# One group of scan inputs moved to GpSimd, two pieces' exponentials moved ahead on ScalarE

## The chip, the cores and the metric

The kernel runs on one core of a Trainium2 chip. The metric is the device time of one execution in microseconds. Names of engines in the profile: PE is TensorE, DVE is VectorE, ACT is ScalarE, POOL is GpSimd, SP is SyncE.

## The reference

The input is 16 sequences of 512 tokens with 128 channels. Each goes through attention, a mixture of eight experts, a state-space layer and the same mixture again, each added to its input. Only the state-space layer matters here. It solves a fixed point by nine evaluations of one step, from y = 0:

```python
def _selective_scan(u, delta, A, Bm, Cm, D):
    def step(h, inp):
        dt_t, u_t, b_t, c_t = inp
        h = jnp.exp(dt_t[:, :, None] * A) * h + (dt_t * u_t)[:, :, None] * b_t[:, None, :]
        y = jnp.einsum('bdn,bn->bd', h, c_t) + D * u_t
        return (h, y)
...
def fp_step(y_prev):
    x_tilde = (x - y_prev) @ W_mix.T + y_prev
    bc = _shift1(y_prev) @ W_bc.T
    Bt = bc_normalize(B0 + bc[..., :D_STATE])
    Ct = bc_normalize(C0 + bc[..., D_STATE:])
    y = _selective_scan(x_tilde, delta, A, Bt, Ct, D)
    return layer_norm(y)
```

There are 256 inner channels and 16 states for each, so one scan has 4096 recurrences over 512 tokens. The step size delta does not depend on y, so exp(delta A) is made once for a sequence and kept.

## The kernel before

All engines run one program each, written out by hand, with semaphores between them; the order of the work on an engine is the order of the code. An outer loop runs over the 16 sequences. For each, attention and the mixture come first, then `ssm_inputs` makes what the state-space layer needs, then come 18 units: a unit is one evaluation of the step on half of the tokens (256). The first of them, `first_unit` on each engine, differs from the others (`scan_unit`), because y is zero and because the exponentials have yet to be made.

A unit has 16 pieces. A piece (m, j) is a group m of four states (`NM` = 4 groups) with two of the eight blocks of 32 channels (`NCB` = 8, j from 0 to 3). It passes through five engines:

- A **fill** makes `scan_in[:, m]`, the product of `du` (delta times u) and the normalised B, tokens on partitions, for all four states of the group and both token blocks. In the first unit before the change VectorE fills groups 0, 1 and 2 (two instructions of 128x1024 each, in `ssm_inputs`), ScalarE fills group 3 (eight instructions of 128x256 with a scale, by its helper `fill`).
- TensorE turns a piece of `scan_in` into PSUM (`scan_input`), four transposes.
- ScalarE makes the **exponentials** of a piece in `da`, two instructions of 128x512, from delta repeated over partitions by TensorE (`repeat_delta`, blocks numbered 0 to 7, each used by all four groups).
- VectorE **scans** the piece: `tensor_tensor_scan` over `da` in SBUF and the turned input in PSUM. Ahead of every second piece it cuts the recurrence between blocks by a memset of `da`, which waits for the exponentials of both pieces.
- POOL multiplies the scanned states by C (`product`, 128x512), and TensorE sums the products over the states (`first_sum`, `sum_states`).

C reaches the products through `crep`: TensorE repeats it into PSUM (`repeat_c`) and ScalarE copies it. `FIRST` is the order of the pieces in the first unit: the four groups with j = 0 (pieces 0 to 3), the four with j = 1, then group by group. `repeat_delta` for blocks 4 and 5 stands on TensorE behind the transposes of pieces 3 and 4, for blocks 6 and 7 behind those of piece 7; the waits for scans keep the PSUM banks free. The next unit's first transposes stand on TensorE behind the last `first_sum`, which waits for POOL's product of piece 13.

Signals count the fills: `filled` for VectorE's groups, `filled_a` for ScalarE's. TensorE waits for them ahead of the transposes of pieces 0 to 3. `du_done` and `bc_normed` say that du and the normalised B and C are there; `dl_rep`, `c_rep` and `c_copied` belong to the repeats of delta and C and to C's copy.

Of the kernel before, what the change touches and what calls it, by code (L numbers as in the profile page):

```python
# [14 lines left out]
P = 128  # L15
# [3 lines left out]
ALU = mybir.AluOpType  # L19
# [101 lines left out]
def hybrid_kernel(nc, t, out):  # L121

    with ExitStack() as ctx:
# [5 lines left out]
        def signal(name, before=0, turn=0, behind=0, unit=1):  # L129
            s = Signal(ctx.enter_context(nc.semaphore(name)), before, turn, behind, unit)  # L130
            sems.append((name, s))
            return s
# [224 lines left out]
        skip_done = signal("skip_done", *front)  # L357
        c_rep = signal("c_rep", *front)
        c_copied = signal("c_copied", *front)
        filled = signal("filled", NM, 2 * NM, NM - 1)  # L360
        filled_a = signal("filled_a", 1)
        scan = (1, 2, 1)
        b_done = signal("b_done", *(NP * n for n in scan))
        scanned = signal("scanned", *(NP * n for n in scan))
# [162 lines left out]
        def _(eng):  # L527
# [233 lines left out]
            def first_unit(at):  # L761

                for p, (m, j) in enumerate(FIRST):
                    if p == 2:
                        eng.wait_ge(c_copied.sem, c_copied.count(at, 1))
                        keep_busy(12, 3)
                    if m == NM - 1:
                        eng.wait_ge(filled_a.sem, filled_a.count(at, 1))
                    else:
                        eng.wait_ge(filled.sem, filled.count(at, m + 1))  # L770
                    if p == NP - 1:
                        eng.wait_ge(da_ready.sem, da_ready.count(at, NP))
                    elif p >= 3:
                        eng.wait_ge(scanned.sem, scanned.count(at, p - 2))
                    scan_input(at, m, j, FIRST_BANK[p])
                    if p == 2:
                        keep_busy(4, 3)
                    for k, behind in enumerate(FIRST_REP_AT):
                        if p == behind:
                            eng.wait_ge(da_ready.sem, da_ready.count(at, NM * ((NK + k) // 2 - 1)))  # L780
                            repeat_delta(at, NK + k)
                    if p == NP - 2:
                        eng.wait_ge(da_ready.sem, da_ready.count(at, NP - 1))
                        repeat_c(at, 1, 6, (0, 1))
                    if p in FIRST_SUM_AT:
                        first_sum(at, FIRST_SUM_AT.index(p))
                repeat_c(at, 1, 6, (2, 3))
                first_sum(at, 4)
# [239 lines left out]
        def _(eng):  # L1028
# [83 lines left out]
            def ssm_inputs(at):  # L1112
                root(at, n_ssm)
                eng.activation(exp_one[:], one[:], ACT.Exp)
                copy_turned(at, n_ssm, xnT[:], bank(4))
                eng.wait_ge(dl_done.sem, dl_done.count(at, 1))

                eng.activation(sp[1], ps[:, 5:7, :].rearrange("p h t -> p (h t)"), ACT.Abs
                               ).then_inc(dl_abs.sem, dl_abs.up(at))
                eng.wait_ge(dl_abs.sem, dl_abs.count(at, 1))  # L1120
                eng.activation(sp[1], sp[1], ACT.Exp, scale=-1.0).then_inc(dl_exp.sem, dl_exp.up(at))
                eng.wait_ge(dl_exp.sem, dl_exp.count(at, 1))
                eng.activation(delta[:].rearrange("p b c -> p (b c)"), sp[1], ACT.Identity, bias=one[:], scale=-0.5
                               ).then_inc(dl_slope.sem, dl_slope.up(at))
                eng.activation(sp[3], sp[1], ACT.Ln, bias=one[:]).then_inc(dl_ln.sem, dl_ln.up(at))
                eng.wait_ge(bc_done.sem, bc_done.count(at, 1))
                eng.activation(bcq[:].rearrange("p b k n -> p (b k n)"), ps[:, 7, 0:TB * 2 * NS],
                               ACT.Square).then_inc(sq_done.sem, sq_done.up(at))
                eng.wait_ge(xmix_done.sem, xmix_done.count(at, 1))
                eng.activation(x_mixed[:].rearrange("p b c -> p (b c)"),  # L1130
                               ps[:, 0:2, :].rearrange("p k c -> p (k c)"), ACT.Copy
                               ).then_inc(x_mixed_a.sem, x_mixed_a.up(at))
                eng.activation(x_bc[:].rearrange("p b c -> p (b c)"), ps[:, 7, 0:P], ACT.Copy)
                eng.wait_ge(ss_done.sem, ss_done.count(at, 1))
                eng.activation(nrm_bank, ss[:], ACT.Sqrt).then_inc(nrm_done.sem, nrm_done.up(at))
                eng.activation(exp_one[:], one[:], ACT.Exp)
                eng.wait_ge(du_done.sem, du_done.count(at, 1))
                eng.wait_ge(bc_normed.sem, bc_normed.count(at, 1))
                fill(at, 0, NM - 1, 0)
                fill(at, 0, NM - 1, 1).then_inc(filled_a.sem, filled_a.up(at))  # L1140
                eng.wait_ge(c_rep.sem, c_rep.count(at, 1))
                eng.activation(crep[:, 0].rearrange("p m t -> p (m t)"),
                               ps[:, 2:4, :].rearrange("p k c -> p (k c)"), ACT.Copy
                               ).then_inc(c_copied.sem, c_copied.up(at))
                for p, (m, j) in enumerate(FIRST):
                    for cb in (2 * j, 2 * j + 1):
                        eng.wait_ge(dl_rep.sem, dl_rep.count(at, cb + 1))
                        g = NCB * m + cb
                        ins = eng.activation(da[:, :, g, :], bank(REP_BANK[cb % 4]).rearrange(
                            "p (f t) -> p f t", f=2), ACT.Exp,  # L1150
                                             scale=decay[:, g:g + 1])
                    ins.then_inc(da_ready.sem, da_ready.up(at))
# [140 lines left out]
        def _(eng):  # L1293
# [246 lines left out]
            def ssm_inputs(at):  # L1540
# [30 lines left out]
                normalise_bc(at, 1, bcn[:].rearrange("p f b k n -> p (f b k) n"), TB)  # L1571
                eng.wait_ge(bc_normed.sem, bc_normed.count(at, 1))
                eng.wait_ge(du_done.sem, du_done.count(at, 1))
                for m in range(NM - 1):
                    for tb in range(HB):
                        ins = eng.tensor_tensor(
                            scan_in[:, m, tb],
                            du[:, 0, tb, :].rearrange("p (e o c) -> p e o c", o=1, c=GC
                                                      ).broadcast_to([P, NCB, NK, GC]),
                            bcn[:, 0, tb, 0, NK * m:NK * (m + 1)].rearrange(  # L1580
                                "p (o k u) -> p o k u", o=1, u=1).broadcast_to([P, NCB, NK, GC]),
                            ALU.mult)
                    ins.then_inc(filled.sem, filled.up(at))
# [171 lines left out]
        def _(eng):  # L1755
# [7 lines left out]

            def first_unit(at):

                eng.wait_ge(stored.sem, stored.count(at, 1))
                for p, (m, j) in enumerate(FIRST):
                    eng.wait_ge(scanned.sem, scanned.count(at, p + 1))
# [104 lines left out]
```

## Time and profile before

| what | us |
|---|---|
| median of 3 runs (10100.03 to 10102.26) | 10101.19 |
| the profiled execution | 10101.61 |
| its span, first to last instruction | 10099.7 |

The profile is of one execution. Its timeline gives the start and duration of instructions of one engine, merged where they follow each other, with the idle time ahead of them and what ended it. The chain of waits follows the end back from instruction to what released it. The view by stages gives each engine's busy time and TensorE's granted clock in given stretches. All starts are counted from the first instruction. The first sequence's fills begin at 194.95, the second's at 822.27.

### The profile page before, as it was taken

To read this page: it belongs to the slowest core of one execution; us is meant where nothing else is said; L and a number is where in the kernel's file an instruction comes from. 1 tells how busy PE (TensorE), PEld (TensorE's weight loads), DVE (VectorE), ACT (ScalarE), POOL (GpSimd) and SP (SyncE) were. 2 spreads that over 40 slices of the span, in tenths; PEclk is the share of its full clock that TensorE was granted. 3 is DMA by queue.
4 is the path that set the end of the run, shared out by engine and by line. 5 is a ranking of instruction groups with operands and counts; after the bars stand their busy time and mean duration, and the time that the engine had idled before them with its cause. 6 is when DMAs were issued, how large, how long until landed. Compare 5 with 4: busy or idle time off the path is not lost.

```text
span 10099.7 us, 255551 instructions
## 1 busy us (share of the span) xinstructions
PE 9181.0 (91%) x86850; PEld 6301.0 (62%) x86850; DVE 8669.9 (86%) x16662; ACT 7113.6 (70%) x14939; POOL 6109.7 (60%) x4900
## 2 busy tenths in 40 slices
PE   7999899998999989999899999999989999999998
PEld 4656656566565665656656566565665656656566
DVE  6988979789797897979979799797997979979798
ACT  5867768677686776857768577685776858668586
POOL 1946829368293782937729377292773927739286
PEclk9999999999999999999999999999999999999999
DMA  1010000100001000010000000000000000000000
GB/s 40 1 21 1 2 20 0 21 1 5 17 0 21 1 5 17 0 21 1 5 17 0 21 1 7 15 0 21 1 10 12 0 21 1 14 8 0 21 1 3
DMA packets 690803, 95.34 MB, mean 9 GB/s; under 512 B 633594, under 2 KB 684989, under 8 KB 685245
## 3 DMA queue, kind: packets, MB, share of 16 engines
q1 hardware_dynamic: 690237, 88.00, 6.6%
q8 instruction: 330, 5.41, 0.2%
q14 instruction: 236, 1.93, 0.1%
HBM read 60.26 MB, written 25.22 MB: 8 GB/s over the span
## 4 chain that ended last, share of the span: by engine, by line
PE 33%; DVE 28%; issue 16%; ACT 10%; POOL 9%; DMA 2%; DVEq 2%; POOLq 0%; SPq 0%; ACTq 0%
DVE work L1672 10%; DVE work L1662 9%; POOL work L1791 9%; ACT scan_in L1177 5%; PE ps L687 5%; PE ps L677 4%; PE ps L672 4%; PE ps L900 3%; PE ps L890 3%; PE ps L594 2%; PE ps L606 2%; PE ps L571 2%; DMA hend<-work 2%; ACT yscT L1210 1%; DVE du L1627 1%
## 5 line engine op out<-in xcount | busy, mean ns | idle before, releaser
L1791 POOL TENSOR_TENSOR work<-work,crep 128x512 f32<-128x512 f32 x4608 | 5758.0, 1275 | 3921.5 <-DVE work L1611 3429.7
L1177 ACT ACTIVATE scan_in<-du,bcn 128x256 f32<-128x256 f32 x8832 | 3692.1, 499 | 33.2 <-DVE bcn L1593 3.1
L1672 DVE TENSOR_TENSOR_SCAN work<-da,hend,ps 128x256 f32<-128x256 f32 x4608 | 3026.1, 726 | 30.6 <-PE ps L900 22.0
L900 PE MATMUL ps<-w_ident,scan_in 128*128 128x128 f32 x18432 | 2480.0, 278 | 375.1 <-ACT scan_in L1177 243.8
L900 PEld LDWEIGHTS ps<-w_ident,scan_in 128*128 128x128 f32 x18432 | 2011.4, 142 | 998.0 <-issue 394.2
L1662 DVE TENSOR_TENSOR_SCAN work<-da,ps 128x512 f32<-128x512 f32 x2048 | 2353.7, 1201 | 53.5 <-issue 24.7
L890 PE MATMUL ps<-work,w_sel 128*32 128x256 f32 x17792 | 1377.8, 391 | 164.3 <-POOL work L1791 163.8
L1098 ACT ACTIVATE work<-ps,w_gate_b 128x512 f32<-128x512 f32 x512 | 351.4, 686 | 830.1 <-PE ps L672 801.7
L890 PEld LDWEIGHTS ps<-work,w_sel 128*32 128x32 f32 x17792 | 356.5, 108 | 644.6 <-POOL work L1791 385.6
L1064 ACT ACTIVATE da<-ps 128x512 f32<-128x512 f32 x1024 | 583.3, 598 | 144.0 <-PE ps L594 127.0
L1410 DVE TENSOR_REDUCE smax<-ps 128x1 f32<-128x512 f32 x1024 | 635.6, 683 | 52.3 <-PE ps L571 50.9
L1502 DVE SCALAR_TENSOR_TENSOR work<-ps,w_up_b,work 128x512 f32<-128x512 f32 x512 | 379.5, 749 | 317.6 <-PE ps L677 302.6
L1161 ACT ACTIVATE u_sb<-ps 128x512 f32<-128x512 f32 x256 | 152.9, 597 | 608.4 <-DVE du L1627 608.4
L853 PE MATMUL ps<-w_ident,bcn 128*32 128x128 f32 x18432 | 568.1, 275 | 0.0
L853 PEld LDWEIGHTS ps<-w_ident,bcn 128*32 128x32 f32 x18432 | 505.6, 111 | 87.5 <-ACT u_sb L1161 59.8
L672 PE MATMUL ps<-xnT,gate_w 128*128 128x512 f32 x1024 | 550.4, 620 | 0.0
L677 PE MATMUL ps<-xnT,up_w 128*128 128x512 f32 x1024 | 538.7, 608 | 11.5 <-DVE work L1502 11.5
L687 PEld LDWEIGHTS ps<-down_w,work 128*128 128x128 f32 x4096 | 488.8, 192 | 87.9 <-issue 78.1
L687 PE MATMUL ps<-down_w,work 128*128 128x128 f32 x4096 | 496.9, 276 | 0.0
L834 PE MATMUL ps<-mix_y,yT 128*128 128x256 f32 x2048 | 484.5, 380 | 0.0
L1511 DVE SCALAR_TENSOR_TENSOR work<-ps,rt,work 128x128 f32<-128x128 f32 x960 | 269.9, 344 | 196.4 <-PE ps L687 196.4
L571 PE MATMUL ps<-da 96*128 96x512 bf16 x1024 | 387.5, 384 | 23.2 <-DMA da<-parts_d 15.6
(201 smaller groups left out, 11707.2 us busy)
## 6 DMA issues: line engine op xcount, KB each, us to landing
da<-parts_d SPq DMA_DIRECT2D x192, 192.0 KB
hend<-work SPq DMA_DIRECT2D x2304, 1.0 KB, 1.8
parts_d<-scan_in SPq DMA_DIRECT2D x80, 256.0 KB, 2.2
da<-pad_d SPq DMA_DIRECT2D x32, 208.0 KB
da<-pad_d SPq DMA_DIRECT2D x32, 192.0 KB
x_in<-in_x SPq DMA_DIRECT2D x17, 256.0 KB, 2.8
out<-work SPq DMA_DIRECT2D x16, 256.0 KB
gate_w<-in_gate_w SPq DMA_DIRECT2D x1, 1024.0 KB, 5.2
```

The costliest lines, as they stand in the source:

```text
L571: mm = eng.matmul(bank(u % 3), q[:, qb * P:(qb + 1) * P], k, start=True, stop=True)
L672: mm = eng.matmul(bank(u % 2), gate_w[:, e, f * P:(f + 1) * P], xnT[:], start=True, stop=True)
L677: mm = eng.matmul(bank(2 + u % 2), up_w[:, e, f * P:(f + 1) * P], xnT[:], start=True, stop=True)
L687: mm = eng.matmul(blocks(6 + e % 2)[:, tb, :], hid[:, e % 2, f, tb * P:(tb + 1) * P], down_w[:, e, f, :], start=(tb == 0 and f == 0), stop ...
L853: mm = eng.matmul(ps[GC * k:GC * (k + 1), bank + m // 2, c:c + P], bcn[:, hf, tb, 1, n:n + 1].broadcast_to([P, GC]), ident[:], start=(m % ...
L890: mm = eng.matmul(ps[GC * q:GC * (q + 1), 3, j % 2 * TH:(j % 2 + 1) * TH], w["sel"][:], prod[:, p % PROD, q % 2 * TH:(q % 2 + 1) * TH], st ...
L900: mm = eng.transpose(ps[:, bank, c:c + P], scan_in[:, m, tb, 2 * j + s].rearrange("p k c -> p (k c)"), ident[:])
L1177: ins = eng.activation(scan_in[:, m, tb, :, k, :], du[:, hf, tb, :].rearrange("p (e c) -> p e c", c=GC), ACT.Copy, scale=bcn[:, hf, tb, 0, ...
L1410: eng.tensor_reduce(smax[:, h % 2, qb:qb + 1], bank(u % 3), AX, ALU.max).then_inc(maxed.sem, maxed.up(at))
L1662: eng.tensor_tensor_scan(hst[:, p % NHID, :], da[:, 0, 2 * p:2 * p + 2, :].rearrange("p s t -> p (s t)"), bank(RING[p % 4]), 0.0, ALU.mult ...
L1672: ins = eng.tensor_tensor_scan(hst[:, p % NHID, half], da[:, 1, 2 * p + s, :], ps[:, RING[p % 4], half], hend[:, 2 * p + s:2 * p + s + 1], ...
L1791: eng.tensor_tensor(prod[:, to, :].rearrange("p (s t) -> p s t", s=2), hst[:, p % NHID, :].rearrange("p (s t) -> p s t", s=2), crep[:, hf, ...
```

## The change

POOL gets the fill of group 2 (`NM - 2`) in the first unit, two instructions of 128x1024 ahead of its products, with the same operands that VectorE had, and a signal of its own, `filled_p`, for which TensorE waits ahead of piece 2. VectorE fills groups 0 and 1 alone. ScalarE makes the exponentials of pieces 0 and 1 first, then copies C, then fills group 3, then makes the other exponentials.

```diff
@@ -357,8 +357,9 @@
         skip_done = signal("skip_done", *front)
         c_rep = signal("c_rep", *front)
         c_copied = signal("c_copied", *front)
-        filled = signal("filled", NM, 2 * NM, NM - 1)
+        filled = signal("filled", NM - 1, 2 * NM, NM - 1)
         filled_a = signal("filled_a", 1)
+        filled_p = signal("filled_p", 1)
         scan = (1, 2, 1)
         b_done = signal("b_done", *(NP * n for n in scan))
         scanned = signal("scanned", *(NP * n for n in scan))
@@ -766,6 +767,8 @@
                         keep_busy(12, 3)
                     if m == NM - 1:
                         eng.wait_ge(filled_a.sem, filled_a.count(at, 1))
+                    elif m == NM - 2:
+                        eng.wait_ge(filled_p.sem, filled_p.count(at, 1))
                     else:
                         eng.wait_ge(filled.sem, filled.count(at, m + 1))
                     if p == NP - 1:
@@ -1134,15 +1137,16 @@
                 eng.wait_ge(ss_done.sem, ss_done.count(at, 1))
                 eng.activation(nrm_bank, ss[:], ACT.Sqrt).then_inc(nrm_done.sem, nrm_done.up(at))
                 eng.activation(exp_one[:], one[:], ACT.Exp)
-                eng.wait_ge(du_done.sem, du_done.count(at, 1))
-                eng.wait_ge(bc_normed.sem, bc_normed.count(at, 1))
-                fill(at, 0, NM - 1, 0)
-                fill(at, 0, NM - 1, 1).then_inc(filled_a.sem, filled_a.up(at))
-                eng.wait_ge(c_rep.sem, c_rep.count(at, 1))
-                eng.activation(crep[:, 0].rearrange("p m t -> p (m t)"),
-                               ps[:, 2:4, :].rearrange("p k c -> p (k c)"), ACT.Copy
-                               ).then_inc(c_copied.sem, c_copied.up(at))
                 for p, (m, j) in enumerate(FIRST):
+                    if p == 2:
+                        eng.wait_ge(c_rep.sem, c_rep.count(at, 1))
+                        eng.activation(crep[:, 0].rearrange("p m t -> p (m t)"),
+                                       ps[:, 2:4, :].rearrange("p k c -> p (k c)"), ACT.Copy
+                                       ).then_inc(c_copied.sem, c_copied.up(at))
+                        eng.wait_ge(du_done.sem, du_done.count(at, 1))
+                        eng.wait_ge(bc_normed.sem, bc_normed.count(at, 1))
+                        fill(at, 0, NM - 1, 0)
+                        fill(at, 0, NM - 1, 1).then_inc(filled_a.sem, filled_a.up(at))
                     for cb in (2 * j, 2 * j + 1):
                         eng.wait_ge(dl_rep.sem, dl_rep.count(at, cb + 1))
                         g = NCB * m + cb
@@ -1571,7 +1575,7 @@
                 normalise_bc(at, 1, bcn[:].rearrange("p f b k n -> p (f b k) n"), TB)
                 eng.wait_ge(bc_normed.sem, bc_normed.count(at, 1))
                 eng.wait_ge(du_done.sem, du_done.count(at, 1))
-                for m in range(NM - 1):
+                for m in range(NM - 2):
                     for tb in range(HB):
                         ins = eng.tensor_tensor(
                             scan_in[:, m, tb],
@@ -1763,6 +1767,17 @@
 
             def first_unit(at):
 
+                eng.wait_ge(du_done.sem, du_done.count(at, 1))
+                eng.wait_ge(bc_normed.sem, bc_normed.count(at, 1))
+                for tb in range(HB):
+                    ins = eng.tensor_tensor(
+                        scan_in[:, NM - 2, tb],
+                        du[:, 0, tb, :].rearrange("p (e o c) -> p e o c", o=1, c=GC
+                                                  ).broadcast_to([P, NCB, NK, GC]),
+                        bcn[:, 0, tb, 0, NK * (NM - 2):NK * (NM - 1)].rearrange(
+                            "p (o k u) -> p o k u", o=1, u=1).broadcast_to([P, NCB, NK, GC]),
+                        ALU.mult)
+                ins.then_inc(filled_p.sem, filled_p.up(at))
                 eng.wait_ge(stored.sem, stored.count(at, 1))
                 for p, (m, j) in enumerate(FIRST):
                     eng.wait_ge(scanned.sem, scanned.count(at, p + 1))
```

Rows of ScalarE's program in `ssm_inputs`, from the load of the table for exponentials on; L1177 is `fill`, L1142 the copy of C, L1149 the exponentials. Before:

```order
L1136 ACT_TABLE_LOAD
L1136 ACTIVATE exp_one<-one 128x1
L1177 ACTIVATE scan_in<-du,bcn 128x8x32 [waits bc_normed,du_done]
L1177 ACTIVATE scan_in<-du,bcn 128x8x32 x7
...
L1142 ACTIVATE crep<-ps 128x1024 [waits c_rep]
...
L1149 ACTIVATE da<-ps,decay 128x2x256 [waits dl_rep]
...
L1149 ACTIVATE da<-ps,decay 128x2x256 [waits dl_rep] x7
```

And with the change, where these are L1181, L1143 and L1153:

```order
L1139 ACT_TABLE_LOAD
L1139 ACTIVATE exp_one<-one 128x1
...
L1153 ACTIVATE da<-ps,decay 128x2x256 [waits dl_rep]
...
L1153 ACTIVATE da<-ps,decay 128x2x256 [waits dl_rep] x3
...
L1143 ACTIVATE crep<-ps 128x1024 [waits c_rep]
L1181 ACTIVATE scan_in<-du,bcn 128x8x32 [waits bc_normed,du_done]
L1181 ACTIVATE scan_in<-du,bcn 128x8x32 x7
L1153 ACTIVATE da<-ps,decay 128x2x256 [waits dl_rep] x4
```

Four exponentials and the copy of C now stand ahead of the fill, whose wait for `bc_normed` and `du_done` has moved behind the wait for `c_rep`.

Rows of POOL's program at the start of `first_unit`; L1791 and L1806 are the products. Before:

```order
L1768 ISA [waits stored]
L1770 ISA [waits scanned]
...
L1791 TENSOR_TENSOR work<-work,crep 128x512 [waits c_copied]
...
L1791 TENSOR_TENSOR work<-work,crep 128x512 [waits scanned]
```

And with the change, where L1773 is the new fill:

```order
L1773 TENSOR_TENSOR scan_in<-du,bcn 128x1024 [waits bc_normed,du_done]
L1773 TENSOR_TENSOR scan_in<-du,bcn 128x1024
...
L1783 ISA [waits stored]
L1785 ISA [waits scanned]
L1806 TENSOR_TENSOR work<-work,crep 128x512 [waits c_copied]
...
L1806 TENSOR_TENSOR work<-work,crep 128x512 [waits scanned]
```

The two fills stand ahead of the wait for the first scan.

## Rows read from the trace of the kernel before

**Rows 1.** The page, part 4: chain that ended last, shares of the span by engine.

```profile
PE 33%; DVE 28%; issue 16%; ACT 10%; POOL 9%; DMA 2%; DVEq 2%; POOLq 0%; SPq 0%; ACTq 0%
```

**Rows 2.** Timeline, VectorE, first sequence: start, us, instruction, [idle before, releaser].

```profile
194.95 6.90 DVE L1576 TENSOR_TENSOR scan_in<-du,bcn 128x1024 f32<-128x1024 f32 x6
201.80 0.06 DVE L1605 MEMSET da<- 128x2 f32 x1
202.01 2.33 DVE L1611 TENSOR_TENSOR_SCAN work<-da,ps 128x512 f32<-128x512 f32 x2
204.29 0.06 DVE L1605 MEMSET da<- 128x2 f32 x1
...
223.72 5.22 DVE L1672 TENSOR_TENSOR_SCAN work<-da,hend,ps 128x256 f32<-128x256 f32 x8 [1.26 <-PE ps L900]
```

**Rows 3.** Timeline, POOL, first products of the first and of the second sequence.

```profile
203.48 10.04 POOL L1791 TENSOR_TENSOR work<-work,crep 128x512 f32<-128x512 f32 x8 [203.03 <-DVE work L1611]
...
214.72 9.89 POOL L1791 TENSOR_TENSOR work<-work,crep 128x512 f32<-128x512 f32 x8
...
830.96 10.04 POOL L1791 TENSOR_TENSOR work<-work,crep 128x512 f32<-128x512 f32 x8 [214.88 <-DVE work L1611]
```

**Rows 4.** Chain of waits, end of the first unit: start, us, what.

```profile
220.86 1.29 POOL work L1791
222.20 0.64 PE ps L796 x8
```

**Rows 5.** Timeline, ScalarE, first sequence.

```profile
194.60 0.20 ACT L1136 ACTIVATE exp_one<-one 128x1 f32<-128x1 f32 x1
195.01 3.31 ACT L1177 ACTIVATE scan_in<-du,bcn 128x256 f32<-128x256 f32 x8 [0.21 <-DVE bcn L1593]
...
199.13 10.47 ACT L1149 ACTIVATE da<-ps,decay 128x512 f32<-128x512 f32 x18
...
211.01 7.62 ACT L1149 ACTIVATE da<-ps,decay 128x512 f32<-128x512 f32 x13 [0.19 <-PE ps L755]
```

**Rows 6.** Stages, fills' first 2 us (sequences 1, 2, 16): engines' busy us (x), PEclk, DMA.

```profile
194.90:196.90 2.00, 2.00 (x80) 1.93 (x76) 1.97 (x3) 1.89 (x5) 0.00 (x0) 1.00 0.04 8
822.30:824.30 2.00, 2.00 (x44) 2.00 (x40) 2.00 (x2) 1.97 (x5) 0.00 (x0) 0.50 0.03 8
9612.10:9614.10 2.00, 2.00 (x52) 2.00 (x48) 1.97 (x3) 1.89 (x6) 0.00 (x0) 0.62 0.06 12
```

**Rows 7.** Timeline, ScalarE, second sequence.

```profile
825.90 1.02 ACT L1142 ACTIVATE crep<-ps 128x1024 f32<-128x1024 f32 x1 [0.27 <-PE ps L853]
826.83 10.50 ACT L1149 ACTIVATE da<-ps,decay 128x512 f32<-128x512 f32 x18
```

**Rows 8.** Timeline, TensorE, delta's repeats and C's, first and second sequence.

```profile
193.16 1.95 PE L755 MATMUL ps<-w_ident,delta 128*32 128x128 f32 x64 [2.28 <-DVE delta L1565]
...
820.48 3.31 PE L755 MATMUL ps<-w_ident,delta 128*32 128x128 f32 x64 [2.27 <-DVE delta L1565]
823.50 2.35 PE L853 MATMUL ps<-w_ident,bcn 128*32 128x128 f32 x64
```

**Rows 9.** Groups by shape, POOL: shapes xcount | busy us, mean ns | idle before.

```profile
L1791 POOL TENSOR_TENSOR work<-work,crep 128x512 f32<-128x512 f32 x4608 | 5758.0, 1275 | 3921.5 <-DVE work L1611 3429.7 <-DVE work L1672 264.1 <-DVE work L1662 147.7
```

**Rows 10.** Groups by shape, VectorE.

```profile
L1576 DVE TENSOR_TENSOR scan_in<-du,bcn 128x1024 f32<-128x1024 f32 x96 | 110.4, 1220 | 0.5
...
L1694 DVE TENSOR_TENSOR work<-work,yT 128x512 f32<-128x512 f32 x32 | 22.2, 693 | 77.5 <-ACT work L1251 76.2
...
L1565 DVE TENSOR_TENSOR delta<-scan_in 128x1024 f32<-128x1024 f32 x16 | 19.5, 1216 | 0.0
```

**Rows 11.** Timeline, VectorE, second sequence.

```profile
829.31 0.06 DVE L1605 MEMSET da<- 128x2 f32 x1
829.50 2.33 DVE L1611 TENSOR_TENSOR_SCAN work<-da,ps 128x512 f32<-128x512 f32 x2
...
831.98 2.33 DVE L1611 TENSOR_TENSOR_SCAN work<-da,ps 128x512 f32<-128x512 f32 x2
```

## Prediction

> **What bounds the kernel now.** I read the page first: the chain that ended last is shared between PE (33%), DVE (28%), ACT (10%) and POOL (9%) [rows 1], so no one engine's busy share says what this change is worth. It touches one stretch, the start of the first unit, which runs once for each of the 16 sequences. I read that stretch in the chain of waits and then engine by engine in the timeline.
>
> In the first sequence VectorE writes all six fills from 194.95 to 201.85 and only then cuts and scans: piece 0's scan starts at 202.01 [rows 2]. POOL's first product starts at 203.48, a quarter of a microsecond after that scan ended, and from there POOL has no gap: eight products in 10.04 us, a skip product, eight more in 9.89 us [rows 3]. The chain of this stretch ends in POOL's product at 220.86 and the sum on TensorE at 222.20 [rows 4], with the transposes of the next unit behind it; VectorE sits 1.26 us idle for these and starts the next unit at 223.72 [rows 2]. So a microsecond by which POOL's row of products starts earlier or later is a microsecond of the sequence, until another engine takes over. ScalarE is nearly as tight: its 32 exponentials run from 199.13 to 218.63 [rows 5], and a pair of pieces takes them 2.33 us (4 at 0.57 us, 10.47 us for 18) where VectorE takes 2.48 us from one memset to the next [rows 2].
>
> The other sequences are not all like the first. The view by stages over the first two microseconds of the fills has TensorE's granted clock at 1.00 in sequences 1 and 11, at 0.62 in the last, and at 0.50 to 0.55 in the other 13, as in the second [rows 6]; that is 1.2 against 2.4 GHz. I count the last with the first two. In the 13, delta's first repeat takes 3.31 us for 64 matmuls where it took 1.95 us, and C's copy has to wait for TensorE until 825.90 [rows 7, 8].
>
> **The change part by part.**
>
> *VectorE loses two fills.* Six take 6.90 us, the last being 1.22 us long, so they start (6.90 − 1.22) / 5 = 1.136 us apart [rows 2]. Two fewer are −2.27 us of VectorE, on the path.
>
> *POOL gains two fills of 128x1024.* Every tensor product of POOL in the trace is 128x512 and takes 1.275 us [rows 9]. Bounds: 1.28 us if size cost nothing, 2.5 us if it all goes by elements (10.04 / 8 = 1.255 us for each 512 [rows 3]). I take 2.5 us, since the nearest rows of size, VectorE's products of 512 and of 1024 elements, take 693 and 1220 ns [rows 10]: most of it goes by elements. The broadcast pattern should add nothing: VectorE's plain sum of the same size takes 1216 ns [rows 10]. Together 5.0 us, in an engine that has been idle for 214.88 us before its first product of the second sequence [rows 3], so there is room; behind these fills stand only the products.
>
> *Do the two engines' fills run beside each other?* This decides the sign, and no row shows it. POOL's products run beside VectorE's scans without loss: a scan has one operand in SBUF and one in PSUM (da, ps), and pairs of them take the same 2.33 us before and after POOL's start at 203.48 [rows 2, 3]. VectorE's instructions with both operands in SBUF (the fills and what makes delta and du ahead of them) stand where POOL is at x0 [rows 3, 6], in each of the 16 sequences. So the bounds are: side by side at their own prices, or one after the other at the sum of both. I take the second. The rows of scans are the nearest in time, but they differ in just the point asked, where the second operand lies, and so they cannot speak for the first bound.
>
> The Trainium skill, "SBUF — State Buffer", section "Who interferes with whom", says that a VectorE instruction with two SBUF inputs contends with a GpSimd instruction that reads SBUF, that whichever issued first holds the shared port for the whole instruction, and that the other fully blocks. No row here shows it; by it the sum is that of the forecast or of the first rival, without it that of the second or third.
>
> *Order, if one excludes the other.* VectorE's first fill follows the normalised B and C on its own engine; POOL needs a wake-up (0.25 us from the end of scan 0, 202.01 + 1.22, to its product at 203.48 [rows 2, 3]) and comes second. When the first fill ends POOL has been waiting and takes its turn, then VectorE, and so on. VectorE's last fill then ends at 194.95 + 4 × 1.136 + 0.08 + 5.0 = 204.57, against 201.85: +2.7 us. Handing over is taken at nothing (0.25 us each at most, 1 us in all).
>
> *ScalarE.* Its order was fill (3.31 us), copy of C (1.0), exponentials. Now: four exponentials, copy, fill, the other 28. With the full clock the repeats of delta are there (193.16 to 195.1 [rows 8]), nothing is idle in between, and the fifth exponential starts where it did, about 201.3. With half the clock the second repeat ends only at 823.8 [rows 8]; ScalarE waits about 1 us for it, does three exponentials, then meets the copy at 825.90 as before. Behind the copy there was 2.27 us of work ahead of the fifth exponential (826.83 to 829.10) and is now a fill of 3.2 us: 0.9 us late. Pieces 2 and 3 then have their exponentials at 832.45 instead of 831.55. Under the forecast that is hidden, since VectorE comes to piece 2 only at about 834.5; without exclusion it is what is late next.
>
> *TensorE.* At piece 2 its queue now waits for POOL's fill, at piece 3 for ScalarE's, which ends 3 us later (201.4). Behind piece 3 stand the repeats of delta for blocks 4 and 5. In the forecast POOL's second fill ends near 202.2 and scan 0 near 205.9, so neither is last. SP's queue is untouched: it follows the scans.
>
> **The sum.** With the full clock (3 sequences) piece 0's scan goes from 202.01 to 204.7, +2.7 us. With half the clock (13) six fills from 822.27 would have ended at 829.17, and VectorE was held by the exponentials until 829.31 [rows 11]; fills that end at 831.87 move its scan from 829.50 to 832.05, +2.55 us. POOL's first product, and its row without gaps, moves by as much, and so does the next unit. 3 × 2.7 + 13 × 2.55 = 41 us on the profiled execution's 10101.61 us (span 10099.7): 10143 us. The median of the runs is 0.4 us under the profiled execution, so the same number holds for it. Where POOL's fill is 10% cheaper this is 8 us less; with 0.15 us for each hand-over it is 10 us more: its own range is 10134 to 10153.
>
> **Rivals.**
> *VectorE keeps its turn until its four fills are done, POOL starts then.* POOL's fills end at 199.6 + 5.0 = 204.6, the first product starts there instead of 203.48, +1.1 us. Piece 2's transposes come at 204.6 and shift the queue behind them (two repeats, pieces 4 and 5), another 0.1 to 0.5 us. 16 × 1.3 = 21 us: 10123. For it: VectorE's fills overlap by 0.08 us, the next is always there before the last is done. It lies on the bound of 0.2% (20 us), about what a measurement of this kernel can tell from no change.
> *Side by side, the exponentials decide.* POOL is done near 200.2, scans start at 199.7. Full clock: piece 2 waits for its exponentials (203.7) and starts at 203.95 instead of 204.49; POOL's row gains 0.55 us. Half clock: piece 2 starts at 832.65 instead of 831.98 [rows 11], POOL's third product at 834.1 instead of 833.43: +0.65 us. 13 × 0.65 − 3 × 0.55 = +7 us: 10109. For it: the scans beside products.
> *Side by side, and TensorE at full clock in this stretch.* The one that ends not slower: 16 × −0.55 = −9 us, 10093. It decides from the point where delta's second repeat is done before ScalarE's table load ends (195.1 against 194.8 [rows 5, 8]); against it, 13 of 16 sequences have the lower clock there, and nothing ahead of it moves.
> *POOL's fill is far dearer than its products.* From 3.85 us each it delays piece 2 even side by side; at 5 us each, exclusion gives 16 × 5 more, beyond the range.
>
> **How the numbers follow.** Alternating 0.42, VectorE first 0.22, side by side 0.24, the same with full clock 0.07, dear fills 0.05. The likeliest is 10143. The range, 10098 to 10153, takes in both forms of exclusion and the side-by-side case, and leaves out the full clock and the dear fills. Slower by over 0.2% are the alternating case, the dear fills and 0.13 of VectorE first: 0.60. Within 0.2% are the rest of that, side by side and the full clock: 0.38. Over 0.2% faster has no mechanism here, 0.02.
>
> **What would show it.** Right: VectorE's fills or POOL's lengthened or with gaps between them, the last of VectorE's four ending near 204.5 after the first began at 194.95, POOL's first product near 206.2, no wait for exponentials at piece 2. VectorE's four ending at 199.6 with POOL's at 204.6 is the first rival; both done by 200.2 and a wait for ScalarE ahead of piece 2 is the second. A POOL fill of 1.3 or 4 us, or POOL's row of products with gaps, would make the prediction wrong in size.

## The result, and the profile after

The changed kernel takes 10127.57 us (median of 11 runs, 10123.28 to 10129.44), beside 10102.11 us for the kernel before (11 runs, 10098.38 to 10105.98). The ratio is 1.0025, with a 95% interval from 1.0016 to 1.0034: 25 us slower, clear of the noise. The forecast was 10143, its range 10098 to 10153. The sign and the taking of turns were right; the size was 16 us off. The first rival, VectorE first, had 10123: by the time alone it is nearer than the forecast, and only the trace parts the two.

The page of the kernel after, the line of part 1 with the engines' busy time, and the line of part 4 with the chain by engine:

```profile
PE 9188.3 (91%) x86850; PEld 6320.8 (62%) x86850; DVE 8701.2 (86%) x16630; ACT 7115.1 (70%) x14939; POOL 6201.5 (61%) x4932
...
PE 33%; DVE 28%; issue 16%; POOL 10%; ACT 9%; DVEq 2%; DMA 1%; POOLq 0%; SPq 0%; ACTq 0%
```

The shares of the chain have hardly moved against [rows 1], so the page does not say where 25 us come from. What is odd stands in part 1: VectorE issues 32 instructions fewer than before, yet is busy for longer (8701.2 against 8669.9 us on the page of before). The groups by shape show where 18 of these 31 us are, in VectorE's fills (128.4 against 110.4 us [rows 10]). VectorE's and POOL's fills of the kernel after (instructions | busy us, mean ns | idle before):

```profile
L1580 DVE TENSOR_TENSOR scan_in<-du,bcn 128x1024 f32<-128x1024 f32 x64 | 128.4, 2065 | 0.5
...
L1773 POOL TENSOR_TENSOR scan_in<-du,bcn 128x1024 f32<-128x1024 f32 x32 | 91.2, 2868 | 3276.9 <-DVE bcn L1597 3276.9
```

A fill of VectorE that took 1220 ns [rows 10] now takes 2065 ns in the mean. One by one, in the timeline of the first sequence, VectorE's four and POOL's two:

```profile
194.68 1.22 DVE L1580 TENSOR_TENSOR scan_in<-du,bcn 128x1024 f32<-128x1024 f32 x1
195.82 2.92 DVE L1580 TENSOR_TENSOR scan_in<-du,bcn 128x1024 f32<-128x1024 f32 x1
198.66 2.91 DVE L1580 TENSOR_TENSOR scan_in<-du,bcn 128x1024 f32<-128x1024 f32 x1
201.49 1.21 DVE L1580 TENSOR_TENSOR scan_in<-du,bcn 128x1024 f32<-128x1024 f32 x1
...
194.80 2.86 POOL L1773 TENSOR_TENSOR scan_in<-du,bcn 128x1024 f32<-128x1024 f32 x1 [194.34 <-DVE bcn L1597]
197.62 2.87 POOL L1773 TENSOR_TENSOR scan_in<-du,bcn 128x1024 f32<-128x1024 f32 x1
```

Put the ends in order: VectorE 195.90, POOL 197.66, VectorE 198.74, POOL 200.49, VectorE 201.57, VectorE 202.70. They are turns, one instruction each; the time that an instruction is blocked is shown inside its own duration. POOL's turn takes 1.76 us, VectorE's 1.08, and VectorE's four end 8.03 us after they began, where six took 6.90 [rows 2]. Behind them, VectorE's and POOL's timelines:

```profile
202.66 0.06 DVE L1609 MEMSET da<- 128x2 f32 x1
202.86 2.33 DVE L1615 TENSOR_TENSOR_SCAN work<-da,ps 128x512 f32<-128x512 f32 x2
205.15 0.06 DVE L1609 MEMSET da<- 128x2 f32 x1
206.69 2.33 DVE L1615 TENSOR_TENSOR_SCAN work<-da,ps 128x512 f32<-128x512 f32 x2 [1.48 <-PE ps L903]
...
226.43 5.21 DVE L1676 TENSOR_TENSOR_SCAN work<-da,hend,ps 128x256 f32<-128x256 f32 x8 [1.26 <-PE ps L903]
...
204.25 2.51 POOL L1806 TENSOR_TENSOR work<-work,crep 128x512 f32<-128x512 f32 x2 [3.76 <-DVE work L1615]
207.99 2.52 POOL L1806 TENSOR_TENSOR work<-work,crep 128x512 f32<-128x512 f32 x2 [1.23 <-DVE work L1615]
210.74 1.27 POOL L1806 TENSOR_TENSOR work<-work,crep 128x512 f32<-128x512 f32 x1 [0.23 <-DVE work L1615]
```

Counted from the first fill, piece 0's scan starts at 8.18 instead of 7.06 us [rows 2], 1.1 us later. But piece 2's starts at 12.01 instead of 9.54 (204.49 in the prediction), and the second unit at 31.75 instead of 28.77 [rows 2]. So more than half of the delay arises behind piece 0, where VectorE waits 1.48 us for TensorE (0.88 to 1.67 us in each of the 16 sequences, none before), and POOL's row of products, without a gap before [rows 3], has gaps. TensorE's timeline at that place:

```profile
199.94 0.66 PE L903 MATMUL ps<-w_ident,scan_in 128*128 128x128 f32 x4
202.76 0.66 PE L903 MATMUL ps<-w_ident,scan_in 128*128 128x128 f32 x4 [2.17 <-DVE scan_in L1580]
203.25 2.54 PE L532 MATMUL ps<-w_ident 128*128 128x128 f32 x12
205.59 1.06 PE L903 MATMUL ps<-w_ident,scan_in 128*128 128x128 f32 x4
```

and its granted clock there, first in the view by stages of the kernel after, then in that of the kernel before (busy us of PE, PEld, DVE, ACT, POOL with their counts, then PEclk):

```profile
201.50:203.50 2.00, 0.74 (x7) 0.74 (x8) 1.85 (x4) 2.00 (x5) 0.00 (x0) 0.99 0.00 0
203.50:205.50 2.00, 2.00 (x12) 2.00 (x11) 1.71 (x3) 2.00 (x5) 1.25 (x2) 0.50 0.05 8
```

```profile
201.50:203.50 2.00, 1.42 (x11) 1.07 (x11) 1.85 (x4) 2.00 (x5) 0.02 (x1) 1.00 0.03 8
203.50:205.50 2.00, 2.00 (x44) 1.46 (x42) 1.87 (x3) 2.00 (x5) 2.00 (x2) 1.00 0.07 1
```

Piece 1's transposes wait for VectorE's last fill. In TensorE's program twelve matmuls of unused work (`keep_busy(12, 3)`, fillers) stand between pieces 1 and 2. Before, they ran in TensorE's idle time, ahead of its wait for group 2; in the timeline of the kernel before:

```profile
200.13 1.47 PE L531 MATMUL ps<-w_ident 128*128 128x128 f32 x12
```

Now they come behind the wait, TensorE has stood still for 2.17 us, the granted clock is 0.50 of full (1.2 GHz) where it was 1.00 (2.4 GHz), and they take 2.54 us. Piece 2 comes behind them.

### The profile page after: what moved, and what is told of

It is laid out like the page before. It is cut to its first block, busy times and chain, and to the rows that moved or that the text cites. A ratio compares the mean times of both kernels' runs of the same rounds, so it can differ in the third digit from the quotient of the medians.

```text
span 10123.8 us, 255568 instructions
## 1 busy us (share of the span) xinstructions
PE 9188.3 (91%) x86850; PEld 6320.8 (62%) x86850; DVE 8701.2 (86%) x16630; ACT 7115.1 (70%) x14939; POOL 6201.5 (61%) x4932
## 4 chain that ended last, share of the span: by engine, by line
PE 33%; DVE 28%; issue 16%; POOL 10%; ACT 9%; DVEq 2%; DMA 1%; POOLq 0%; SPq 0%; ACTq 0%
POOL work L1806 10%; DVE work L1676 10%; DVE work L1666 9%; PE ps L688 5%; PE ps L678 4%; PE ps L673 4%; ACT scan_in L1181 4%; PE ps L903 4%; PE ps L893 3%; PE ps L595 2%; PE ps L607 2%; PE ps L572 2%; ACT yscT L1214 1%; DVE stats L1307 1%; DMA hend<-work 1%
## 5 line engine op out<-in xcount | busy, mean ns | idle before, releaser
L1806 POOL TENSOR_TENSOR work<-work,crep 128x512 f32<-128x512 f32 x4608 | 5759.4, 1275 | 576.9 <-DVE work L1676 276.2
L1181 ACT ACTIVATE scan_in<-du,bcn 128x256 f32<-128x256 f32 x8832 | 3692.1, 499 | 29.9
L1773 POOL TENSOR_TENSOR scan_in<-du,bcn 128x1024 f32<-128x1024 f32 x32 | 91.2, 2868 | 3276.9 <-DVE bcn L1597 3276.9
```

Of the source, the lines that this page charges most:

```text
L1181: ins = eng.activation(scan_in[:, m, tb, :, k, :], du[:, hf, tb, :].rearrange("p (e c) -> p e c", c=GC), ACT.Copy, scale=bcn[:, hf, tb, 0, ...
L1806: eng.tensor_tensor(prod[:, to, :].rearrange("p (s t) -> p s t", s=2), hst[:, p % NHID, :].rearrange("p (s t) -> p s t", s=2), crep[:, hf, ...
```

## The experiments

Times are medians in us, beside the kernel before as measured together with each run. "Unit 2" is the time from the end of the normalised B and C to the second unit's first scan, "sequence" the time from one such end to the next, both means of the first 15 sequences, worked out from starts and ends in the trace.

| run | us | before | ratio, 95% | unit 2 | sequence |
|---|---|---|---|---|---|
| before | 10102.11 | | | 28.96 | 627.81 |
| after | 10127.57 | 10102.11 | 1.0025 [1.0016, 1.0034] | 31.77 | 629.25 |
| act_only | 10102.86 | 10101.85 | 1.0002 [0.9993, 1.0011] | 29.48 | 627.89 |
| pool_only | 10132.00 | 10101.85 | 1.0029 [1.0018, 1.0040] | 31.78 | 629.62 |
| pool_writes | 10103.60 | 10101.85 | 1.0002 [0.9993, 1.0011] | 29.66 | 627.89 |
| pool_behind | 10101.82 | 10101.85 | 1.0000 [0.9991, 1.0009] | 29.60 | 627.83 |
| fillers_first | 10105.64 | 10101.51 | 1.0004 [0.9995, 1.0013] | 30.00 | 627.82 |
| no_fillers | 10110.92 | 10101.51 | 1.0008 [0.9999, 1.0018] | 30.39 | 628.28 |
| late_unit | 10094.01 | 10101.51 | 0.9993 [0.9984, 1.0002] | 29.42 | 627.33 |
| skip_early | 10083.51 | 10101.51 | 0.9981 [0.9972, 0.9990] | 28.21 | 626.17 |
| late_scans | 10158.88 | 10101.57 | 1.0056 [1.0043, 1.0070] | 32.97 | 631.32 |
| late_scans_half | 10109.29 | 10101.57 | 1.0009 [1.0000, 1.0018] | 30.18 | 628.19 |
| late_scans_2 | 10134.45 | 10102.35 | 1.0032 [1.0020, 1.0044] | 31.74 | 629.89 |

**ScalarE's part alone** (act_only): the changed kernel with POOL's fill taken out and all three groups on VectorE again.

```diff
...
-                for m in range(NM - 2):
+                for m in range(NM - 1):
...
-                ins.then_inc(filled_p.sem, filled_p.up(at))
```

> ScalarE's part alone: exponentials of pieces 0 and 1 ahead of C's copy and of its fill; VectorE fills all three groups again, POOL none. Theory (the loss comes from VectorE's and POOL's fills taking turns): VectorE's six fills take 6.9 us again, scan 0 starts 7.1 to 7.3 us after the first fill, and only the fifth exponential comes later where TensorE has the lower clock, 0.6 us a sequence: 10102 to 10112 us. Rival (the new order on ScalarE is the main cost): most of the 25 us stays, 10120 us or more.

No difference from before. VectorE's timeline in the first sequence shows a wait of the kind that the side-by-side rival named, piece 2 held by its exponentials:

```profile
202.67 2.33 DVE L1612 TENSOR_TENSOR_SCAN work<-da,ps 128x512 f32<-128x512 f32 x2
205.82 0.06 DVE L1606 MEMSET da<- 128x2 f32 x1 [0.83 <-ACT da L1150]
```

Unit 2 comes half a microsecond later, and the sequences are as long as before.

**POOL's part alone** (pool_only): ScalarE's old order of fill, copy, exponentials.

```diff
...
+                fill(at, 0, NM - 1, 0)
+                fill(at, 0, NM - 1, 1).then_inc(filled_a.sem, filled_a.up(at))
...
                 for p, (m, j) in enumerate(FIRST):
-                    if p == 2:
...
```

> POOL's part alone: POOL fills group 2, ScalarE keeps its order of before. Theory (turns): VectorE's four fills take 8.0 us with two of them near 2.9 us, and the time is that of the whole change, 10122 to 10131 us. Rival (ScalarE's order is the main cost): the same four fills, but 10110 us or less.

The whole loss is here, a microsecond above what was expected; VectorE's fills take 2066 ns in the mean, POOL's 2868, as in the changed kernel. ScalarE's order is not its cause.

**POOL writes and does not read** (pool_writes): POOL sets group 2 to zero by memset, behind one tiny product that keeps its waits; the input of group 2 in the first unit is left out.

```diff
...
+                eng.tensor_tensor(held[:, 32:34], du[:, 0, 0, 0:2], du[:, 0, 1, 0:2], ALU.mult)
                 for tb in range(HB):
-                    ins = eng.tensor_tensor(
...
+                    ins = eng.memset(scan_in[:, NM - 2, tb], 0.0)
```

> As changed, but POOL writes zeros into group 2 by two memsets of 128x1024 behind one tiny product that carries the waits, so POOL reads next to nothing; the input of group 2 in the first unit is left out. Theory (the two engines exclude each other in reading SBUF): VectorE's four fills take 4.6 us, none over 1.3 us, scan 0 about 5 us after the first fill, piece 2 held by exponentials at 9 to 10 us; 10090 to 10112 us. Rival (writing, or POOL at work as such, excludes too): fills of 2 us or more stay, 10115 us or more.

VectorE's and POOL's timelines of this kernel:

```profile
194.73 4.63 DVE L1580 TENSOR_TENSOR scan_in<-du,bcn 128x1024 f32<-128x1024 f32 x4
...
194.85 1.16 POOL L1772 TENSOR_TENSOR held<-du 128x2 f32<-128x2 f32 x1 [194.40 <-DVE bcn L1597]
195.95 1.84 POOL L1774 MEMSET scan_in<- 128x1024 f32 x2
```

VectorE's four fills take 4.63 us, 1220 ns each, with 1.84 us of POOL's memsets beside them. The tiny product, whose start falls into VectorE's first fill, is shown with 1.16 us and ends at 196.01, just after that fill (195.95); VectorE loses nothing measurable to it. So it is POOL's reading beside VectorE's fills that excludes, not its writing, nor its being at work.

**POOL after VectorE** (pool_behind): POOL waits until VectorE's four fills are done.

```diff
                 eng.wait_ge(bc_normed.sem, bc_normed.count(at, 1))
+                eng.wait_ge(filled.sem, filled.count(at, NM - 2))
```

> As changed, but POOL's two fills wait until VectorE's four are done, so they run beside scans with one operand in PSUM. It prices POOL's fill by itself. Theory (turns; in them a POOL fill held 1.8 us net of the 2.86 us it shows): VectorE's fills 1.22 us, POOL's about 1.8 us each, done 8.3 us after the first fill, first product there or at 8.5; 10098 to 10113 us. Rival (a POOL fill takes 2.5 us or more by itself, and VectorE only stretched it a little): done at 9.7 us or later, products late by 1 us, 10118 us or more.

The loss is gone. POOL's timeline gives the price of a fill by itself, once VectorE only scans (which takes 2.33 us a pair, as ever):

```profile
201.14 1.89 POOL L1774 TENSOR_TENSOR scan_in<-du,bcn 128x1024 f32<-128x1024 f32 x1
```

That is 1.89 us, where 2.5 were forecast.

**The fillers ahead of piece 1** (fillers_first): the turns stay, only TensorE's order changes.

```diff
-                    if p == 2:
+                    if p == 1:
                         eng.wait_ge(c_copied.sem, c_copied.count(at, 1))
```

> As changed, but TensorE's twelve filler matmuls, with their wait for C's copy, stand ahead of piece 1 instead of ahead of piece 2. VectorE's and POOL's turns stay as they are. Theory (half of the loss is TensorE's order: piece 1 waits for VectorE's last fill, and the fillers and piece 2 come behind it at the lower clock): piece 2's scan starts near 10.7 us after the first fill instead of 12.0, unit 2 about 1.3 us or more earlier than with the change; 10102 to 10118 us. Rival (only the turns on VectorE count): unit 2 within 0.4 us of the change's 31.78, 10120 us or more.

VectorE's timeline of this kernel, in which the fills end 8.03 us after they began, as in the changed kernel:

```profile
202.59 2.33 DVE L1615 TENSOR_TENSOR_SCAN work<-da,ps 128x512 f32<-128x512 f32 x2
204.87 0.06 DVE L1609 MEMSET da<- 128x2 f32 x1
205.07 2.33 DVE L1615 TENSOR_TENSOR_SCAN work<-da,ps 128x512 f32<-128x512 f32 x2
```

Piece 0's scan is as late (8.18 us behind the first fill), but piece 2 follows without a wait, and about 21 of the 25 us are gone (4.1 us remain, within the noise: the interval takes in 1). With this order unit 2 is still 1.04 us late, and no sequence is longer for it in the mean. So the turns cost little by themselves; for most of the loss the fillers behind the wait are needed too.

**No fillers** (no_fillers): the same twelve matmuls left out.

```diff
                         eng.wait_ge(c_copied.sem, c_copied.count(at, 1))
-                        keep_busy(12, 3)
```

> As changed, without the twelve filler matmuls ahead of piece 2 (filler work that no result uses). It parts order from clock. If the order alone counts: piece 2's scan near 10.7 us after the first fill, as with the fillers moved, and as fast or faster. If the lower clock counts too: the clock still falls while TensorE waits for piece 1, and what comes behind pays for it; unit 2 later than with the fillers moved, by 0.3 us or more.

Piece 2's scan is as early as in fillers_first, but the granted clock falls all the same, and delta's next repeats are late for it. TensorE's timeline at piece 1's transposes, and the view by stages over two microseconds from 0.6 us behind the start of piece 0's scan, of this kernel and then of fillers_first:

```profile
202.94 1.97 PE L902 MATMUL ps<-w_ident,scan_in 128*128 128x128 f32 x8 [3.31 <-DVE scan_in L1579]
...
203.70:205.70 2.00, 2.00 (x11) 2.00 (x10) 1.87 (x4) 2.00 (x5) 1.27 (x2) 0.50 0.05 8
```

```profile
202.49 1.09 PE L903 MATMUL ps<-w_ident,scan_in 128*128 128x128 f32 x8 [2.00 <-DVE scan_in L1580]
...
203.20:205.20 2.00, 2.00 (x40) 1.75 (x42) 1.87 (x4) 2.00 (x5) 1.22 (x1) 1.00 0.00 0
```

TensorE stood still for 3.31 us in the first and for 2.00 us in the second. Unit 2 parts the shares: 31.77 us with the fillers behind the wait, 30.39 without them, 30.00 with them ahead of it. So 1.38 us come with the fillers, which take 2.54 us at the lower clock and 1.47 at the full one, and 0.39 us with the lower clock of the work behind. About 5 us separate the two medians (10110.92 and 10105.64, measured together), with overlapping intervals, so the times do not show the second share.

**A delay between the units** (late_unit): 68 memsets of 128x1 on VectorE ahead of unit 2, into columns that nothing reads, on the kernel before.

```diff
...
                 hold(eng)
+                for k in range(68):
+                    eng.memset(held[:, 32 + k:33 + k], 0.0)
```

> The kernel before, with 68 small memsets on VectorE between the first unit and the second, some 4 us of which 1.3 us fill VectorE's wait there: the second unit starts about 2.8 us later, as with the change, and nothing else is touched. Theory (some of a delay comes back later in the sequence, because the stretches of lower clock fall elsewhere): the sequence gets longer by 1.2 to 2.0 us, 10120 to 10134 us. Rival (a delay at this point is paid in full, and the change saves 1.2 us a sequence elsewhere): 10141 to 10150 us.

A miss: the 68 memsets took 1.33 us together, 20 ns each, so that unit 2 came only 0.5 us later. It says nothing of a delay of 2.8 us. The sequences of its trace are 0.5 us shorter than before, and its time is not clear of the noise.

**Delays ahead of the first scan** (late_scans, late_scans_half, late_scans_2): 143, 72 and 102 such memsets on the kernel before.

```diff
...
             def first_unit(at):
+                for k in range(143):
+                    eng.memset(held[:, 32 + k:33 + k], 0.0)
```

> The kernel before, with 143 small memsets on VectorE (about 20 ns each, measured) between its last fill and its first scan: all scans and products of the first unit start 2.8 us later, as with the change, and no order or operand is touched. Theory (a delay of the first unit is partly given back in the rest of the sequence, whatever caused it): unit 2 starts 2.8 us or a little more later, the rest of the sequence is 1.0 to 1.6 us shorter, 10118 to 10132 us. Rival (a delay is paid in full, and the change itself saves time elsewhere): 10143 to 10150 us.

> The same with 72 memsets, 1.4 us. Theory: unit 2 starts about 1.4 us later, more than half of it is given back, 10102 to 10114 us. Rival (paid in full): 10122 to 10128 us.

VectorE's timeline of late_scans, whose delay came out at 3.75 us (203.56 to 207.31), with a gap of issue after 92 memsets:

```profile
203.56 1.99 DVE L1601 MEMSET held<- 128x1 f32 x92
205.87 1.47 DVE L1601 MEMSET held<- 128x1 f32 x51 [0.32 <-issue]
```

Unit 2 is 4.0 us later and each sequence 3.5 us longer: nearly the full price, outside of both expectations. With the half, unit 2 is 1.2 us later and a sequence 0.4 us longer, inside the theory's range. A third size was set so that unit 2 is as late as in the changed kernel:

> The same with 102 memsets, some 2.6 us (the 143 gave 3.6 us, the 72 gave 1.4 us), so that unit 2 starts as late as with the change, 2.4 to 3.0 us. Theory (how much comes back later depends on how late the first unit ends, not on what made it late): the sequence is 1.1 to 1.9 us longer, 10119 to 10132 us. Rival (the change itself saves time later in the sequence): 2.2 us or more longer, 10137 us or more.

Unit 2 at 31.74, as in the changed kernel (31.77), and 32 us slower than before, as against 25 there; pool_only, with unit 2 at 31.78, is 30 us slower. It falls between the two expectations, as near to the one as to the other (10132 and 10137). So a delay of that size, made in another way, is enough for the whole loss of the changed kernel; whether the change saves a few microseconds later in the sequence is not decided. And the price of a delay is no constant.

**Where part of the delay comes back.** The traces of the runs show it, no run of its own tests it. Starts of VectorE's first fill in sequences 2 to 5 of the kernel after:

```profile
823.36 1.22 DVE L1580 TENSOR_TENSOR scan_in<-du,bcn 128x1024 f32<-128x1024 f32 x1
1454.11 1.22 DVE L1580 TENSOR_TENSOR scan_in<-du,bcn 128x1024 f32<-128x1024 f32 x1
2082.94 1.22 DVE L1580 TENSOR_TENSOR scan_in<-du,bcn 128x1024 f32<-128x1024 f32 x1
2713.45 1.22 DVE L1580 TENSOR_TENSOR scan_in<-du,bcn 128x1024 f32<-128x1024 f32 x1
```

They are 630.75, 628.83 and 630.51 us long: two lengths. Of the first 14, six take 630.4 to 630.8 us and eight 628.5 to 629.0; of the kernel before, 13 take 627.3 to 628.2. In a long one the 2.8 us are paid nearly in full, in a short one 0.7 us of them. late_scans has 14 long ones (631.1 to 632.0), late_scans_2 eight long and six short. On VectorE sequences 2 and 3, a long and a short one, agree within 0.3 us through the first unit and the loop of units behind it; they part by 0.8 us at 428 us behind the fills and by 1.1 us between 566 and 573, and at the second place the lower clock falls on different work. In the view by stages of the kernel after, 568.6 us behind the first fill of sequence 2 and of sequence 3:

```profile
1392.00:1394.60 2.60, 2.60 (x4) 1.01 (x3) 2.33 (x19) 0.60 (x1) 0.00 (x0) 0.50 0.01 3
...
2022.80:2025.40 2.60, 2.60 (x7) 1.14 (x6) 2.43 (x8) 0.69 (x1) 0.00 (x0) 1.00 0.00 0
```

The long one has 1.2 GHz there and the short one 2.4. What decides where these stretches fall in a sequence was not tried and stays open. The change is not all of it. Delta's first repeat in sequence 1, ahead of which no kernel here has other work, takes 1.95 us or a hundredth more in seven of the 13 traces and 3.0 to 3.4 us in the other six; it took 1.95 us in the kernel before [rows 8]. TensorE's timeline of the kernel after, this repeat in sequences 1 and 2:

```profile
192.89 3.37 PE L756 MATMUL ps<-w_ident,delta 128*32 128x128 f32 x64 [2.28 <-DVE delta L1569]
...
821.57 1.95 PE L756 MATMUL ps<-w_ident,delta 128*32 128x128 f32 x64 [2.28 <-DVE delta L1569]
```

**A version that beats both** (skip_early): on the kernel before, POOL's first skip product moves out of the row of products, into its idle time behind VectorE's fills.

```diff
                 eng.wait_ge(stored.sem, stored.count(at, 1))
+                eng.wait_ge(filled.sem, filled.count(at, NM - 1))
+                first_skip(at, 0)
...
-                    if p == NP // 2 - 1:
-                        first_skip(at, 0)
```

> A version meant to beat both: the kernel before, with POOL's first skip product moved from the middle of its sixteen products to a place ahead of the first, behind VectorE's last fill, where POOL is idle and no VectorE instruction with two SBUF operands runs. Theory (POOL's row without gaps sets the start of unit 2, and its skip product costs 1.28 us in it): products 8 to 13 about 1 us earlier, unit 2 at 27.9 instead of 28.9 us after the first fill, then held by ScalarE; 10085 to 10097 us. Rival (a gain of 1 us at this point is lost to the lower clock): within 5 us of before.

POOL's timeline of this kernel; VectorE's fills end at 200.95, its first scan is at 201.11:

```profile
201.21 1.27 POOL L1784 TENSOR_TENSOR skip_u<-x_mixed,w_skip 128x512 f32<-128x512 f32 x1 [200.76 <-DVE scan_in L1576]
202.49 10.12 POOL L1791 TENSOR_TENSOR work<-work,crep 128x512 f32<-128x512 f32 x8
```

18 us less than before (0.9981, interval 0.9972 to 0.9990), 44 less than the changed kernel. Unit 2 comes 0.75 us earlier and a sequence is 1.64 us shorter, again in two lengths: seven at 625.0 to 625.7 and seven at 626.9 to 627.5. Here a gain is paid out at more than its size.

## Why the prediction was right in sign and wrong in size

**Does one exclude the other, and in turns?** Right. The forecast took the bound at the sum of both and the order by turns; the six ends show it, and pool_writes and pool_behind show that it is POOL's reading at the time of VectorE's fills. The Trainium skill, "SBUF — State Buffer", section "Who interferes with whom", says that a VectorE instruction with two SBUF inputs contends with a GpSimd instruction that reads SBUF, not with one that only writes it. The traces agree: fills of 2.9 us that wait for the other engine's, and fills of 1.22 us beside POOL's memsets. The rivals side by side are refuted; so is VectorE first, whose four fills would have ended at 199.3 instead of 202.7.

**"POOL gains two fills of 128x1024 … I take 2.5 us."** Wrong: 1.89 us alone, 1.76 in its turn. An engine's rows at one size give no slope, and VectorE's two sizes were taken for POOL's. With the measured turns VectorE's delay is 8.03 − 6.90 = 1.1 us where the forecast had 2.7.

**"In the forecast POOL's second fill ends near 202.2 and scan 0 near 205.9, so neither is last."** This is the step that failed. It looked at the waits for POOL's and ScalarE's fills, ahead of pieces 2 and 3, and not at piece 1, which waits for VectorE's last fill, nor at the twelve fillers behind it. They put piece 2's scan 2.5 us later instead of 1.1. fillers_first shows the size: without that order 4 us are left, which the noise covers.

**"POOL's first product, and its row without gaps, moves by as much, and so does the next unit."** Half right. The first product came 9.57 us behind the first fill, where the forecast had about 11.25, and the row got gaps. The next unit moved by 2.81 us, near the forecast's 2.55 to 2.7: a fill that was cheaper and a wait that was overlooked nearly cancelled. That is luck: read by its sum alone, the term would have passed for right.

**The sum, paid in full in each sequence.** Wrong by half: 2.81 us of delay became 1.44 us a sequence. Paid in full in 16 sequences they would be 45 us, and they are 23; this, and not the size of the delay, is why 25 us came of the forecast's 41. As far as the traces show, without a run that tests it, the later stages of eight sequences in fourteen met the lower clock elsewhere. The prediction took the clock of before for the clock of after; sequence 2 began at half clock before (3.31 us for delta's repeat [rows 8]) and at full clock after (1.95 us), sequence 1 the other way round.

**ScalarE.** Right: nothing waits for exponentials at piece 2 in the changed kernel, and where the turns are gone (act_only, pool_behind) they are what is late next. In act_only 12 sequences wait 0.7 to 0.8 us for them at piece 2 (0.9 was forecast for half clock), and the four in which delta's first repeat took 1.95 us do not wait, as forecast for the full clock.

## What to carry to other kernels

Before work of two SBUF operands goes from VectorE to GpSimd, look at what VectorE does in that stretch: beside fills with both operands in SBUF GpSimd takes turns with it, beside scans that read PSUM, or by writing alone, it cost VectorE nothing here (skip_early, pool_writes). When an early producer gets later, follow the consumer's queue instruction by instruction, fillers included: work put there to use idle time becomes delay once that idle time has moved. And where the clock changes in the course of a kernel, a microsecond on the path is not worth a microsecond; time it before adding it up over the repeats.

## What was not expected of the hardware

- The turns are strict, though VectorE's next fill is always ready: VectorE and POOL one by one until POOL's two are done, the same in all 16 sequences. The waiting is shown as busy time (2.9 us for 1.1 us of work), so that an engine's busy share rises while it does less.
- POOL's tensor product of 128x1024 takes 1.89 us beside VectorE's scans (pool_behind), that of 128x512 1.275 us: twice the elements cost half as much again. Its memset of 128x1024 takes 0.95 us.
- VectorE's memsets of 128x1 follow each other every 20 to 30 ns (68 in 1.33 us) though one is shown with 60 ns, and after 92 of them comes a gap of 0.32 us (late_scans and late_scans_2).
- A delay of 1 us or more in the first unit was charged at between nothing and nine tenths: 1.04 us at 0.0 (fillers_first), 1.22 at 0.38 (late_scans_half), 2.81 at 1.44 (after), 2.78 at 2.08 (late_scans_2), 4.01 at 3.5 us a sequence (late_scans).
